# A graph layer's node stage: the order of its first two groups, and of its last group on VectorE

## The diff under test

TensorE makes group 1's node sums and layer 1 directly behind layer 1 of group 0; VectorE makes the node sums of group 1 first in turn 0. At the end the last group has buffers of its own for its rows and its mix rows (free columns of `acc`), its mix rows are loaded before the rows of group 23 are stored, and in turn NN + 1 = 26 VectorE makes the diagonal, scale and split of group 24 ahead of most of the work on group 23's rows.

```diff
+        def own_rows(r):
+            return acc[:, CC:CC + 1, (NN - 2) * NW:(NN - 1) * NW] if is_last(r) else rows_u
+        def own_mix(r):
+            return acc[:, CC + 1:CC + 2, (NN - 2) * NW:(NN - 1) * NW] if is_last(r) else xmix
...
 SyncE
             def mix_rows(g):
-                ge(sp, s.row_stored, 48 * g)
-                sp.dma_start(xmix[:, 0:n, :], xm_pairs[:, ds(2 * g, n), :]).then_inc(s.xmix_in, 16)
+                if is_last(g):
+                    sp.wait_ge(s.xmix_in, 16 * g)
+                else:
+                    ge(sp, s.row_stored, 48 * g)
+                sp.dma_start(own_mix(g)[:, 0:n, :], xm_pairs[:, ds(2 * g, n), :]).then_inc(s.xmix_in, 16)
...
+            mix_rows(NN - 1)
             store_rows(NN - 2)
-            mix_rows(NN - 1)
...
 TensorE
             def body_n(g, do):
-                if do[0]:
+                first = isinstance(g, int) and g == 0
+                if do[0] and not (isinstance(g, int) and g == 1):
                     for b in range(ZB):
                         layer1(g, b)
+                if first:
+                    node_sums(1)
+                    for b in range(ZB):
+                        pe.wait_ge(s.z1_out, b + 1)
+                        layer1(1, b)
...
-                if do[4]:
+                if do[4] and not first:
                     node_sums(g + 1)
...
 VectorE
             def residual(r):
-                ge(dve, s.row_stored, 48 * r)
-                v.scalar_tensor_tensor(rows_u[:, 0:n, :], pY[:, 0:n, :], 1 / WS, xres[:, 0:n, :], ALU.mult, ALU.add)\
+                rows_r = own_rows(r)
+                if not is_last(r):
+                    ge(dve, s.row_stored, 48 * r)
+                v.scalar_tensor_tensor(rows_r[:, 0:n, :], pY[:, 0:n, :], 1 / WS, xres[:, 0:n, :], ALU.mult, ALU.add)\
...
             def body_n(g, do):
                 if do[2]:
                     variance(ve2, 1, s.var2_ready, s.ve2_done, g - 2)
+                if isinstance(g, int) and g == NN + 1:
+                    diagonal(rs2, s.rstd2, s.diag2_done, g - 2)
+                    scale(zs2, s.rsb2_ready, s.norm2, g - 2)
+                    residual(g - 3)
+                    for h in range(2):
+                        split(aT2, zs2, s.relu2, s.a2_split, g - 2, h)
+                    normalise(g - 3)
+                    join(g - 3)
+                    finish_rows(g - 3)
+                    return
+                if isinstance(g, int) and g == 0:
+                    node_sums(1)
                 if do[3]:
                     residual(g - 3)
...
-                if do[4]:
+                if do[4] and not (isinstance(g, int) and g == 0):
                     node_sums(g + 1)
```

More of the change, by code:

```diff
@@ L258, in gps_kernel, with tiles_of @@
         accw = acc[:, :, :].bitcast(f16)
+        def tiles_of(g):
+            return min(2, NT - 2 * g) if isinstance(g, int) else 2
         def sums(g):
@@ L266, in hTs, with is_last @@
             return accw[:, CC + part:CC + part + 1, ds(g * 2 * NW, 2 * NW)].rearrange("p o (a b) -> p (o a) b", b=NW)[:, :, 0:cols(g)]
+        def is_last(r):
+            return isinstance(r, int) and r == NN - 1
+        def own_rows(r):
+            return acc[:, CC:CC + 1, (NN - 2) * NW:(NN - 1) * NW] if is_last(r) else rows_u
+        def own_mix(r):
+            return acc[:, CC + 1:CC + 2, (NN - 2) * NW:(NN - 1) * NW] if is_last(r) else xmix
         a = Carver(aT_words)
@@ L296, in gps_kernel @@
         orow, yrow = [late(C) for _ in range(4)], [late(C) for _ in range(2)]
+        assert late.at <= (CC + 1) * pl.wid + (NN - 2) * NW and tiles_of(NN - 1) == 1
         gbig = Carver(big[:, 0:CC * H + HC * H])
@@ L418, in halves @@
             return -(-width(g) // (2 * P))
-        def tiles_of(g):
-            return min(2, NT - 2 * g) if isinstance(g, int) else 2
         def cols(g):
@@ L583, in store_rows @@
                 sp.wait_ge(s.xn2_done, g + 1)
-                sp.dma_start(chosen_rows[:, ds(2 * g, n), 0, :], rows_u[:, 0:n, :]).then_inc(s.row_stored, 16)
+                sp.dma_start(chosen_rows[:, ds(2 * g, n), 0, :], own_rows(g)[:, 0:n, :]).then_inc(s.row_stored, 16)
                 sp.wait_ge(s.base_out, g + 1)
-                sp.dma_start(chosen_rows[:, ds(2 * g, n), 1, :], xmix[:, 0:n, :]).then_inc(s.row_stored, 16)
-                sp.dma_start(out_rows[:, ds(2 * g, n), :], xmix[:, 0:n, :]).then_inc(s.row_stored, 16)
+                sp.dma_start(chosen_rows[:, ds(2 * g, n), 1, :], own_mix(g)[:, 0:n, :]).then_inc(s.row_stored, 16)
+                sp.dma_start(out_rows[:, ds(2 * g, n), :], own_mix(g)[:, 0:n, :]).then_inc(s.row_stored, 16)
             residual_rows(0)
@@ L692, in body @@
                     n = tiles_of(r)
+                    rows_r, mix_r = own_rows(r), own_mix(r)
                     pool.wait_ge(s.xmix_in, 16 * (r + 1))
                     for t in range(n):
-                        g.tensor_tensor(xmix[:, t, :], xmix[:, t, :], bprow, ALU.add).then_inc(s.xmix_done, 1)
+                        g.tensor_tensor(mix_r[:, t, :], mix_r[:, t, :], bprow, ALU.add).then_inc(s.xmix_done, 1)
                     powers(ve3, rs3, s.u_eps, s.u_rstd, r, n)
@@ L698, in body @@
                     for t in range(n):
-                        g.tensor_tensor(rows_u[:, t, :], rows_u[:, t, :], bngrow, ALU.mult).then_inc(s.u_affine, 1)
+                        g.tensor_tensor(rows_r[:, t, :], rows_r[:, t, :], bngrow, ALU.mult).then_inc(s.u_affine, 1)
                     for t in range(n):
                         pool.wait_ge(s.u_affine, 4 * r + t + 1)
-                        g.tensor_tensor(rows_u[:, t, :], rows_u[:, t, :], bnbrow, ALU.add).then_inc(s.u_affine, 1)
+                        g.tensor_tensor(rows_r[:, t, :], rows_r[:, t, :], bnbrow, ALU.add).then_inc(s.u_affine, 1)
                 if do[0]:
@@ L1663, in residual @@
                 dve.wait_ge(s.xres_done, 2 * r + n)
-                ge(dve, s.row_stored, 48 * r)
-                v.scalar_tensor_tensor(rows_u[:, 0:n, :], pY[:, 0:n, :], 1 / WS, xres[:, 0:n, :], ALU.mult, ALU.add)\
+                rows_r = own_rows(r)
+                if not is_last(r):
+                    ge(dve, s.row_stored, 48 * r)
+                v.scalar_tensor_tensor(rows_r[:, 0:n, :], pY[:, 0:n, :], 1 / WS, xres[:, 0:n, :], ALU.mult, ALU.add)\
                     .then_inc(s.u_done, 1)
                 dve.wait_ge(s.u_done, r + 1)
-                moments(rows_u, st3, mv3, ve3, s.u_eps, r, 0)
+                moments(rows_r, st3, mv3, ve3, s.u_eps, r, 0)
             def normalise(r):
@@ L1674, in normalise @@
                 for t in range(n):
-                    i_ = v.tensor_scalar(rows_u[:, t, :], rows_u[:, t, :], rs3[:, t:t + 1], nm3[:, t:t + 1],
+                    i_ = v.tensor_scalar(own_rows(r)[:, t, :], own_rows(r)[:, t, :], rs3[:, t:t + 1], nm3[:, t:t + 1],
                                          ALU.mult, ALU.add)
@@ L1683, in join @@
                 dve.wait_ge(s.xmix_done, 2 * r + n)
-                v.scalar_tensor_tensor(xmix[:, 0:n, :], rows_u[:, 0:n, :], 0.0, xmix[:, 0:n, :], ALU.max, ALU.add)\
+                mix_r = own_mix(r)
+                v.scalar_tensor_tensor(mix_r[:, 0:n, :], own_rows(r)[:, 0:n, :], 0.0, mix_r[:, 0:n, :], ALU.max, ALU.add)\
                     .then_inc(s.x2_done, 1)
                 dve.wait_ge(s.x2_done, r + 1)
-                moments(xmix, st4, mv4, ve4, s.x2_eps, r, 2 * n)
+                moments(mix_r, st4, mv4, ve4, s.x2_eps, r, 2 * n)
             def finish_rows(r):
@@ L1693, in finish_rows @@
                 for t in range(n):
-                    i_ = v.tensor_scalar(rows_u[:, t, :], xmix[:, t, :], rs4[:, t:t + 1], nm4[:, t:t + 1],
+                    i_ = v.tensor_scalar(own_rows(r)[:, t, :], own_mix(r)[:, t, :], rs4[:, t:t + 1], nm4[:, t:t + 1],
                                          ALU.mult, ALU.add)
@@ L1697, in finish_rows @@
                 dve.wait_ge(s.xn2_done, r + 1)
-                v.tensor_tensor(xmix[:, 0:n, :], xmix[:, 0:n, :], rows_u[:, 0:n, :], ALU.add)\
+                v.tensor_tensor(own_mix(r)[:, 0:n, :], own_mix(r)[:, 0:n, :], own_rows(r)[:, 0:n, :], ALU.add)\
                     .then_inc(s.base_out, 1)
@@ L1701, in finish_rows @@
                     dve.wait_ge(s.w_done, 4 * r + t + 1)
-                    v.tensor_tensor_reduce(wdump, rows_u[:, t, :], wrrow, 1.0, 0.0, ALU.mult, ALU.add,
+                    v.tensor_tensor_reduce(wdump, own_rows(r)[:, t, :], wrrow, 1.0, 0.0, ALU.mult, ALU.add,
                                            wcol[:, t:t + 1]).then_inc(s.w_done, 1)
```

## The program it belongs to

```python
xn = _layernorm(x)
h = (1.0 + eps) * xn + segment_sum(xn[src] + e, dst)       # e: a two-layer net of the edge's attributes
h = relu(_ln(h @ w1 + b1, g1, be1))                        # 256 -> 1024, node stage, layer 1
h = relu(_ln(h @ w2 + b2, g2, be2))                        # 1024 -> 1024, layer 2
y = h @ w3 + b3                                            # 1024 -> 256, layer 3
gnn = relu(_ln(xn + y, bn_g, bn_b))
x = x + gnn + mix(xn)
x = x + ffn(_layernorm(x))                                 # weights = _layernorm(x) @ wr + br; top half only
```

## Where the time went without the edit

| | |
|---|---|
| median of 3 runs | 2221.66 us (2219.76 to 2226.77) |
| the profiled execution | 2215.93 us, span 2214.1 us, granted clock 0.96 |
| busy: PE, DVE, ACT, POOL | 84%, 71%, 49%, 60% of the span |
| node stage, first matmul to last row (group 24) | about 1096.9 to 1999.3 us |
| group 1's node sums on PE (L1151 x8, at 1117.47) | 2.87 us |
| a half bank's eviction on ACT, mean of L886 and of L892 | 492 and 505 ns |

### Profiler output for the unedited kernel

One profiled execution on the slowest core, in us unless ns is written; L12 is line 12 of the kernel. 1 busy time (PEld: TensorE's weight loads), 2 busy tenths in 40 slices (PEclk: granted clock), 3 DMA queues, 4 the chain that ended last, 5 costly groups with the idle time before them and its releaser, 6 DMA issues.

```text
span 2214.1 us, 54341 instructions
## 1 busy us (share of the span) xinstructions
PE 1868.5 (84%) x18301; PEld 1554.6 (70%) x18301; DVE 1576.7 (71%) x3755; ACT 1087.7 (49%) x2330; POOL 1336.5 (60%) x1357
## 2 busy tenths in 40 slices
PE   0298888878878788998679999999999999972897
PEld 0176666667666677777568888888888888862465
DVE  6686777777777788998536677676676766765664
ACT  4564545555555444444246655556555555530321
POOL 4677777777777777777425556465564655641411
PEclk9999999999999989999789999999999999985999
DMA  7445555555555567888500010111101111021400
GB/s 201 132 140 157 145 154 148 153 149 154 145 157 148 155 210 248 256 261 260 154 1 25 29 43 28 43 43 33 43 28 43 43 33 43 29 83 57 122 22 28
DMA packets 173989, 240.39 MB, mean 109 GB/s; under 512 B 39841, under 2 KB 135969, under 8 KB 173776
## 3 DMA queue, kind: packets, MB, share of 16 engines
q0 software_dynamic: 40816, 112.57, 17.6%
q1 hardware_dynamic: 115232, 107.40, 15.7%
q10 hardware_dynamic: 17856, 19.28, 2.6%
HBM read 189.02 MB, written 50.12 MB: 108 GB/s over the span
## 4 chain that ended last, share of the span: by engine, by line
PE 51%; DMA 11%; POOL 11%; issue 10%; DVE 10%; ACT 3%; DVEq 1%; SPq 1%; POOLq 0%; ACTq 0%
PE ps L1181 23%; POOL arena L655 10%; PE ps L1164 6%; PE ps L1193 6%; DMA arena<-gather_table,arena 5%; PE ps L1049 4%; PE ps L1292 3%; PE ps L1305 3%; DMA arena<-in_wall 3%; PE ps L1151 2%; DMA arena<-in_src 2%; DMA xn_rows<-arena 1%; DVE arena L1442 1%; PE ps L1029 1%; PE ps L1209 1%
## 5 line engine op out<-in xcount | busy, mean ns | idle before, releaser
L655 POOL DMA_INDIRECT arena<-gather_table,arena x784 | 753.5, 961 | 247.2 <-issue 219.2
L1181 PE MATMUL ps<-arena,big 128*128 128x256 f16 (+1 forms) x4800 | 525.6, 270 | 0.0
L1049 PE MATMUL ps<-arena 128*128 128x128 f16 x6272 | 407.1, 226 | 128.2 <-DMA arena<-gather_table,arena 77.4
L1181 PEld LDWEIGHTS ps<-arena,big 128*128 128x128 f16 x4800 | 461.8, 98 | 57.4
L1049 PEld LDWEIGHTS ps<-arena 128*128 128x128 f16 x6272 | 377.7, 101 | 172.4 <-issue 135.4
L681 POOL TENSOR_TENSOR arena<-arena 128x512 f32<-128x512 f32 (+1 forms) x150 | 200.8, 1338 | 261.0 <-ACT arena L892 255.6
L886 ACT ACTIVATE arena<-ps,b 128x256 f32<-128x256 f32 (+1 forms) x400 | 170.5, 492 | 380.9 <-PE ps L1164 181.2
L789 ACT ACTIVATE arena<-ps 128x512 f16<-128x512 f32 x392 | 232.3, 593 | 230.3 <-PE ps L1029 230.0
L1442 DVE SCALAR_TENSOR_TENSOR arena<-ps,arena 128x512 f16<-128x512 f32 x392 | 257.9, 683 | 104.2 <-ACT arena L789 102.1
L774 ACT ACTIVATE ps<-arena 128x512 f32<-128x512 f32 x392 | 235.2, 600 | 114.4 <-DVE arena L1442 113.4
L1029 PE MATMUL ps<-arena 64*128 64x256 f32 x1568 | 228.2, 410 | 10.0 <-ACT ps L774 6.9
(11 more groups left out here) (203 smaller groups left out, 2497.1 us busy)
## 6 DMA issues: line engine op xcount, KB each, us to landing
arena<-in_ea SPq DMA_DIRECT2D x196, 128.0 KB
arena<-gather_table,arena POOLq DMA_INDIRECT x784
chosen_rows<-arena SPq DMA_DIRECT2D x48, 256.0 KB, 2.3
arena<-in_wall SPq DMA_DIRECT2D x16, 512.0 KB
split_weights<-arena SPq DMA_DIRECT2D x16, 512.0 KB
big<-in_x SPq DMA_DIRECT2D x7, 896.0 KB, 7.1
gather_table<-arena SPq DMA_DIRECT2D x7, 896.0 KB, 4.8
arena<-in_x SPq DMA_DIRECT2D x49, 128.0 KB
```

Of the source, the lines that this page charges most:

```text
L655: g.indirect_dma_start(xg[:, e, :], None, table, bass.IndirectOffsetOnAxis(idx[:, e:e + 1].bitcast(mybir.dt.uint32), 0))\
L1049: i_ = mm(psS[:, c * W:(c + 1) * W], rows, oh[j % 2][:, e, :], start=e == 0 and part == 0, stop=e == GE - 1 and part == 1)
L1181: i_ = mm(pZ[b][:, k * NW:k * NW + cols(g)], w2[:, a_, c * H + j * P:c * H + (j + 1) * P], aT1[:, b_, c * NW:c * NW + cols(g)], start=c == ...
```

## Timing with the edit

The kernel needs nearly the same time, 0.31% more.

| | before | with the change |
|---|---|---|
| median of 20 runs each, us | 2219.21 (2211.15 to 2228.48) | 2225.5 (2220.83 to 2233.97) |
| ratio | | 1.0031, 95% interval 1.0021 to 1.0041 |
| profiled execution: span, us | 2214.1 | 2219.0 |
| from the first layer-1 matmul of group 0 to the last row of group 24, us | 896.47 | 904.39 |

The change makes the kernel slower by 0.31% of 2219.21 us, some 6.9 us (4.7 to 9.1 by the interval); the medians are 6.3 us apart. The ratio and its interval are what is compared from here on. The spans cannot be subtracted as they stand: the edge stage ended 3.5 us earlier in the profiled execution with the change, and the change does not touch it.

What follows compares the result with a forecast made beforehand. The node stage was taken as bound by TensorE, with one group's dependent chain setting the time at its two ends. Front 1 to 5 us slower and end about 1 us either way summed to about 2.5 us slower: 2224 us, range 2217 to 2231.

Steps and rivals of the forecast that it cites:

- The step on the front's chain: Start of the node stage: group 0's variance stands behind layer 1 of group 1, putting layer 2 at 1131 to 1135.
- The step on the clock: Layer 2 at the front starts after some 10 us of near idleness, costing an estimated 2.5 us.
- forecast 1 to 5: Front of the node stage, chain and clock together: 1 to 5 us slower.
- forecast sign: Whole kernel: about 2.5 us slower on 2221.7, called no change; within 0.3% 0.70, slower 0.18.
- The step on the end: Last group: layer 3 about 3 us earlier, group 23's rows later, residual 24 behind them; about 1 us, either way.
- The strongest way to the other side: Both ends: warmer clock through the first chain, group 23's rows overlapping better; gain some 7 us, 2214 us; faster 0.12.

## Review

### Why the prediction was right, and where it was too small

**Main cause.** The kernel became 0.31% slower (ratio 1.0031, 1.0021 to 1.0041) because at the front TensorE, which takes its matmuls in program order, has the variance of group 0 (four short matmuls that the layer norm waits for) behind layer 1 of group 1. The sums for that variance were ready 11.04 us behind the start of layer 1 of group 0; TensorE took it at 18.55 us, where it had taken it at 10.98 before. Layer 2 starts no earlier (29.76 us behind layer 1 of group 0, before 29.42), and TensorE's idle time, 8.50 us in one piece, now stands directly ahead of layer 2, whose first matmuls then run at half clock: its first two banks (96 matmuls) take 13.43 us instead of 10.64. With the front part alone (the move of group 1's layer 1) the kernel took 1.0020 (1.0009 to 1.0030) of the time before, with the end part alone (the last group's buffers and its new order on VectorE) 1.0007 (0.9994 to 1.0021). With matmuls that do nothing in the idle stretch, and all else as changed, the two banks took 10.64 us and the kernel 1.0001 (0.9991 to 1.0011). With the variance and the spread of group 0 (the two matmuls that hand its inverse root to all partitions) ahead of layer 1 of group 1, layer 2 started at 24.18 us, at full clock, and the kernel took 0.9985 (0.9972 to 0.9999).

**The step on the front's chain held.** The prediction laid the pieces end to end: node sums, layer 1 of group 1, the 8.7 us from variance to split less 1, the second half of the split and ScalarE's eviction, both hidden before. It put layer 2 at 1131 to 1135 where it had begun at 1132.3, so from 1.3 us earlier to 2.7 later; measured from layer 1 of group 0 it came 0.34 us later. The chain from variance to the first half of the split took 7.5 us. VectorE's part of the node sums took 2.6 us instead of 2.1: its last step ran 1.09 us, part of it beside a GpSimd addition, and 0.69 us in the kernel before, with no GpSimd work beside it.

**The step on the clock had the right mechanism, and one of its places was left out.** An estimated 2.5 us for a layer 2 that starts after near idleness was 2.8 us in one trace and 1.8 in two others. The prediction gave no working for it; the trace of the kernel before has the same size in layer 1 of group 1, which ran behind 4.19 us of idle time and took 7.91 us, where layer 1 of group 2 took 5.41. But the two traces with 1.8 lose 2.8 us more in layer 1 of group 2, and the one with 2.8 loses 1.7 there, behind a stall of 2.3 us that the kernel before has as well. The front therefore cost 4.3 to 5.4 us up to layer 1 of group 3, at the upper edge of the forecast 1 to 5. This is the mis-sized term: the sum was 2.5 us with the end, where 6.9 us were measured. Whether the slow layer 1 of group 2 belongs to the 8.50 us of idle time is not shown: it came in all three traces with them (7.08 to 8.21 us), but also with the variance ahead (6.82), where layer 2 ran at full clock; in the three traces with the old front and in the one with the stretch filled it took 5.41 or 5.42.

**How near the forecast came, and by what luck.** The change had the forecast sign, at 2.8 times the forecast size. That 2224 us stands so near the measured 2225.5 is partly luck: the forecast was built on 2221.66 us, the median of three runs, and the median of 20 runs before is 2219.21, so a base 2.5 us too high hid more than half of what the sum lacked. The time lies in the forecast range of 2217 to 2231. The 0.3% that the change was to stay within, with a chance of 0.70, lies inside the measured interval of 0.21 to 0.41%, so whether that bound held is not decided.

**The step on the end held.** Layer 3 of group 24 started 3.9 us earlier behind the last variance (forecast about 3), group 23's rows were done 3.8 us later (forecast about 4), the residual of group 24 stood behind them in VectorE's order, and its chain shrank from 8.90 to 7.98 us (forecast: by about 1). The whole stretch took 26.12 us instead of 25.80, and 25.72 with the end part alone. With the own buffers but the old order it took 24.83: the buffers' small gain was given back by the order.

**The strongest way to the other side** was that a warmer clock and a better overlap of group 23's rows would gain some 7 us. The clock did stay up in the first chain (the variance of group 0 took 0.50 us instead of 1.01, its spread 0.70 instead of 1.22, at a granted clock of 1.00 instead of 0.50), but it was down when layer 2 began; and group 23's rows overlapped no better. A gain of the front was there to be had, but by another order on TensorE.

**What stays open.** Layer 2 of group 24 took 12.1 to 13.3 us in the two traces of the whole change, and 10.88 before. The half clock there came in all four traces that had layer 1 of group 1 ahead of the variance, but also in one with the old front (13.16 us), and one trace of a kernel cannot tell whether the change makes it likelier. With that half clock the traces account for the loss: from layer 1 of group 0 to the last row of group 24 the two traces of the whole change took 7.9 and 7.2 us longer than the one before, of which 4.8 and 5.3 lie at the front, 2.4 and 1.2 in layer 2 of group 24, and 0.3 behind the last variance. Nor can the timing exclude a cost of the end part by itself, whose interval reaches 1.0021. Why layer 1 of group 2 runs at the lower clock is open too.

### What to carry to other kernels

Work that is moved into an idle stretch pays only if what the chain waits for does not stand behind it in the same in-order queue; issue the short dependent steps (here a variance of four matmuls and a spread of two) first, and the long independent work after them. Count the idle time that is left, and where it stands: here TensorE's waits ahead of layer 2 came to 12.9 us, 8.50 of them in one piece right ahead of the long matmuls, where they had been 10.0 us in three pieces of at most 4.2, and the long matmuls then paid with their clock as well. On an engine that works in order, making one group's step earlier makes another group's later, so follow both until the point where they meet.

### What the runs showed of the hardware

In the three traces with 8.50 us of idle time the next 96 matmuls took 1.8 to 2.8 us longer (12.41 to 13.43 us instead of 10.64); in the first 3 us of each the granted clock was 0.50, which is 1.2 GHz, the lower of its two levels. After a stall of 2.3 to 2.9 us both the full and the lower clock came. Ahead of layer 2 of group 24 TensorE waits 2.85 us in the kernel before and 2.86 us with the change; the layer then starts at 1957.50 and at 1959.28. Windows of the kernel before, the stall and the layer behind it (each row: the stretch, its length, busy time and instructions of PE, PE's weight load, DVE, ACT and POOL, then the granted clock and what the DMA moved):

```profile
1954.20:1957.00 2.80, 0.01 (x1) 0.04 (x1) 2.52 (x8) 0.00 (x0) 2.48 (x4) 1.00 0.19 38
1957.50:1968.00 10.50, 10.50 (x190) 10.50 (x189) 9.87 (x19) 4.16 (x9) 6.69 (x7) 1.00 0.01 3
```

Windows of the kernel with the change, in the same layer:

```profile
1961.00:1965.00 4.00, 4.00 (x46) 4.00 (x45) 3.61 (x5) 3.34 (x7) 4.00 (x5) 0.59 0.02 4
1965.00:1972.00 7.00, 7.00 (x130) 7.00 (x127) 6.69 (x17) 2.83 (x12) 2.02 (x3) 1.00 0.17 54
```

Before, 190 matmuls ran at 1.00; with the change 46 took 4 us at 0.59 before the clock was full. One trace therefore does not say what a short stall costs. The Trainium skill, page "TensorE: Matmul & The Clock Gate", section "Part 1: The HAM clock gate", says that the lower of the two clocks is the default, that activity releases the higher one, and that the number of slow matmuls varies from run to run; the traces here agree: in the first 6.8 us of layer 2 of group 0, 37 matmuls were done in one trace of the whole change (granted clock 0.58) and 47 in the other (0.73), and its two banks took 13.43 and 12.41 us.
